# Transposing two context tiles after the keys, and the feed-forward activations by DMA

## What was changed

In the first stage the transposes of the next sequence's context tiles 0 and 1 stand right after the keys (before, tile 1 stood after the first value tile), and those of tile 2 after value tile 0. The transposes of the normalized queries move up by one place. VectorE takes the mapped keys in order of tile. The row statistics of the next queries are taken at sequence 1, and the normalization stays at sequence 2. The output weights are set up one quarter for each sequence of group 1, in a bank of the M ring, and the weight statistics go into group 2. In the second stage hq and uq are transposed by DMA on SyncE's queue into double-buffered tiles and no longer by TensorE with a ScalarE copy; the last step of hq moves from VectorE to ScalarE, behind the last Silu; gate and value get three pairs of banks; the output product moves behind the output projection; the loop is unrolled; two carrier instructions go; and woutT is loaded after the first DMA transpose.

```diff
+            WO_GROUP = SUM_GROUPS - 1
-                M_RING += [None] + [("v", r, j) for j in range(NT)]
+                M_RING += [("wo", r, 0)] + [("v", r, j) for j in range(NT)]
...
                             if turns:
                                 transpose_ctx(g, mode, r + 1, 0)
+                                if not opening:
+                                    transpose_ctx(g, mode, r + 1, 1)
                             pe.wait_ge(kt_ok, (b + 1) * KC)
                             mapped_keys(g, r, (0, 1))
-                            if not (first and r == 0):
+                            if not opening:
                                 kv(b - 1)
                             mapped_keys(g, r, (2,))
...
+                            if g == WO_GROUP:
+                                setup_weight("o", r, LATER_DONE + r)
+                            if g == SUM_GROUPS and r == 0:
+                                weight_sums()
                             for j in range(NT):
                                 values(g, r, j)
...
+                                elif j == 0 and turns:
+                                    transpose_ctx(g, mode, r + 1, 2)
...
-                            dve.wait_ge(kmap_mm, 2 * b + 1)
-                            for half in range(2):
-                                for j in range(NT - 1):
+                            for j in range(NT):
+                                dve.wait_ge(kmap_mm, 2 * b + 1 + j // 2)
+                                for half in range(2):
                                     kmap_out(b, r, j, half)
-                            dve.wait_ge(kmap_mm, 2 * b + 2)
-                            for half in range(2):
-                                kmap_out(b, r, NT - 1, half)
+                                if j == 1 and turns and not (first and r == 0):
+                                    lo_ctx(g, mode, r + 1, 1)
...
+                            if r == 1 and mode != "last":
+                                row_statistics(g + 1)
                             if r == 2 and mode != "last":
-                                layernorm(g + 1)
+                                normalize(g + 1)
...
-        UT, WO, OUT, QT = 0, 1, 6, 7
-        GV = ((2, 3), (4, 5))
+        WO, OUT = 0, 1
+        GV = ((2, 3), (4, 5), (6, 7))
...
-            for i in range(UN):
-                emit(i, i)
-            with eng.Fori(1, loop_to // UN) as k:
-                for m in range(UN):
-                    emit(k * UN + m, m)
-            for i in range(loop_to, NTILE + 3):
+            for i in range(NTILE + 3):
                 emit(i, i % UN)
...
+                    if active(i, 1):
+                        sp.wait_ge(hq_ok, i)
...
+                        sp.dma_start(hT[:, (m - 1) % 2], hq[:], transpose=True).then_inc(hT_ld[(m - 1) % 2], 16)
+                        if i == 1:
+                            sp.dma_start(woutT[:], wout_dram).then_inc(wout_ld, 16)
+                    if active(i, 2):
+                        for w in range(2):
+                            sp.wait_ge(uq_ok, (i - 2) * 2 + w + 1)
...
+                            sp.dma_start(uT[:, m % 2, 8 * w:8 * w + 8, :], uq[:, w * HID // 2:(w + 1) * HID // 2], transpose=True
+                                         ).then_inc(uT_ld[m % 2], 16)
...
+                    if active(i, 0):
+                        act.wait_ge(ln, (i + 1) * LN_STEPS)
+                        if not (isinstance(i, int) and i == 0):
+                            act.wait_ge(hT_ld[(m - 1) % 2], turned(i, m, 1, 1))
+                        nc.scalar.activation(hq[:], hround[:], ACT.Copy, bias=-ROUND).then_inc(hq_ok, 1)
```

More of the change, by code:

```diff
@@ L150, in flamingo_gated_layer @@
             KV_BANK = 6
-            SUM_BANK = M_BANKS[-1]
+            SUM_BANK = M_BANKS[0]
             ATTN_BANKS = (6, 7)
@@ L221, in wait_emptied @@
                 n = ring.index(job) - nb
-                if ring[n] is None:
+                if ring[n][0] == "wo" and (g if n >= 0 else g - 1) != WO_GROUP:
                     n -= nb
@@ L226, in wait_emptied, with groups @@
                     pe.wait_ge(*EMPTIED[kind](g if n >= 0 else g - 1, r, i))
-            def groups(eng, group):
+            def groups(group):
                 for g in range(SUM_GROUPS):
                     group(g, "sum")
-                yield
                 for g in range(SUM_GROUPS, GV_GROUPS):
@@ L404, in group @@
                                     load_tile(sp, t, t)
-                    for _ in groups(sp, group):
-                        pass
+                    groups(group)
                     store_attn(B - 2)
@@ L445, in group @@
                                 rstd(g + 1)
-                    for _ in groups(pool, group):
-                        pass
+                    groups(group)
                 @block.scalar
@@ L496, in denominators, with magnitudes, ternary_bf16 @@
                         last.then_inc(den_ok, 1)
[L498 to L507, removed]
+                    def magnitudes(g, r, chunks):
+                        for i in chunks:
+                            n = (g * GB + r) * SUM_PER_SLOT + i
+                            act.wait_ge(w_ld[n % 2], (n // 2 + 1) * 16)
+                            if n:
+                                act.wait_ge(asum_ok, n)
+                            nc.scalar.activation(ternb[:], w_stage[:, n % 2, :], ACT.Abs,
+                                                 accum_out=abs_sum[:, n:n + 1]).then_inc(asum_ok, 1)
+                    def ternary_bf16(g, r):
                         q = (g - SUM_GROUPS) * GB + r
@@ L517, in group @@
                             b = g * GB + r
+                            opening = first and r == 0
                             for c in range(KC):
+                                if r == 0 and not first:
+                                    hi_x(g, mode, c)
                                 act.wait_ge(kt_mm, b * KC + c + 1)
@@ L521, in group @@
                                                      bias=bias_col[:, 1, c:c + 1]).then_inc(kt_ok, 1)
-                                if r == 0 and not first:
-                                    hi_x(g, mode, c)
-                            if first and r == 0:
+                            if opening:
                                 setup_small()
@@ L531, in group @@
                                 hi_ctx(g, mode, r + 1, 0)
-                            if not (first and r == 0):
+                            if opening:
+                                for j in range(1, NT):
+                                    for m in range(2 * j - 2, 2 * j):
+                                        setup_weight("q", m, WV_DONE + m)
+                                    hi_ctx(g, mode, r + 1, j)
+                            else:
+                                if turns:
+                                    hi_ctx(g, mode, r + 1, 1)
                                 kv_copy(b - 1)
                                 denominators(b - 1)
[L535 to L540, removed]
+                                if g == WO_GROUP:
+                                    setup_weight("o", r, LATER_DONE + r)
+                                if mode == "sum":
+                                    magnitudes(g, r, range(SUM_PER_SLOT - 1))
+                                else:
+                                    ternary_bf16(g, r)
                                 if turns:
-                                    hi_ctx(g, mode, r + 1, j)
+                                    hi_ctx(g, mode, r + 1, 2)
+                                if mode == "sum":
+                                    magnitudes(g, r, range(SUM_PER_SLOT - 1, SUM_PER_SLOT))
                             if r == 0:
@@ L550, in group @@
                                     nc.scalar.activation(qmap[:, p, :], m_bank(("qmap", 0, p))[:, 0:GQ], ACT.Relu).then_inc(qmap_ok, 1)
-                            if first and r == 0:
-                                weights(g, mode, r)
+                            if opening:
+                                magnitudes(g, r, range(SUM_PER_SLOT))
                                 act.wait_ge(bv_ld, 16 * BV_LOADS)
@@ L558, in _ @@
                     act.wait_ge(small_ld, 16 * SMALL_LOADS)
-                    for _ in groups(act, group):
-                        for m in range(KC):
-                            setup_weight("o", m, LATER_DONE + m)
+                    groups(group)
                     kv_copy(B - 1)
@@ L669, in group @@
                             b = g * GB + r
+                            if r == 0 and not first:
+                                lo_x(g, mode, 0)
                             if b >= 2:
@@ L677, in group @@
                             if r == 0 and not first:
-                                for c in range(2, KC):
-                                    lo_x(g, mode, c)
+                                lo_x(g, mode, KC - 1)
```

(116 more changed lines are left out.)

90 lines of the change are left out of this document (34 added, 56 removed).

## The computation

```python
def block(x, ctx, mask):                       # x [32,100,512], ctx [32,361,512]
    n = layernorm(x)
    q, k, v = heads(n @ Wq.T + bq), heads(ctx @ Wk.T + bk), heads(ctx @ Wv.T + bv)
    q1, k1 = relu(q @ Wqf.T), relu(k @ Wkf.T) * mask
    kv = einsum('bhnf,bhne->bhfe', k1, v)
    att = einsum('bhmf,bhfe->bhme', q1, kv) / (einsum('bhmf,bhf->bhm', q1, k1.sum(2))[..., None] + 1e-8)
    x = x + tanh(g0) * (merge(att) @ Wo.T + bo)
    y = layernorm(x)
    h = y * rsqrt(mean(y * y) + 1e-5) * w_norm
    value, gate = split(act_quant8(h) @ ternary(w_gv).T)   # 2 x 2048
    u = value * silu(gate)
    return x + tanh(g1) * (y + act_quant8(u) @ ternary(w_out).T)
```

## Baseline

| what | us |
|---|---|
| median of 3 runs (lowest, highest) | 1387.06 (1381.27, 1388.92) |
| the profiled execution: its time, its span | 1384.72, 1382.3 |
| PE, DVE, ACT, POOL busy over the span | 1297.9, 839.1, 533.3, 190.0 |
| 60 to 960 us (first stage): PE, DVE busy | 861.4, 475.5 |
| 960 to 1020 us (between the stages): PE, DVE busy | 37.0, 35.2 |
| 1060 to 1350 us (feed-forward loop): PE, DVE, ACT busy, matmuls | 290.0, 256.8, 165.5, 1602 |

### One profiled run, no edit

One profiled execution on the slowest core, in us unless ns is written; L12 is line 12 of the kernel. 1 busy time (PEld: TensorE's weight loads), 2 busy tenths in 40 slices (PEclk: granted clock), 3 DMA queues, 4 the chain that ended last, 5 costly groups with the idle time before them and its releaser, 6 DMA issues. The chain is left out here.

```text
span 1382.3 us, 31148 instructions
## 1 busy us (share of the span) xinstructions
PE 1297.9 (94%) x13079; PEld 1013.0 (73%) x13079; DVE 839.1 (61%) x1521; ACT 533.3 (39%) x905; POOL 190.0 (14%) x229
## 2 busy tenths in 40 slices
PE   6998998899999999999999999999489999999997
PEld 5787887788888888889888888888345555555553
DVE  4246433663663574566366357446478888889884
ACT  3333443333233233233323332323145556556463
POOL 0000000000000000000000000000134544445441
PEclk9999999999999999999999999999789999999998
DMA  5142224312312232123232323211721111111110
GB/s 169 49 142 75 94 85 132 118 58 56 96 60 83 74 102 83 60 63 89 65 96 65 83 67 98 70 38 43 214 83 63 53 49 65 46 53 61 46 38 23
DMA packets 115970, 107.28 MB, mean 78 GB/s; under 512 B 56784, under 2 KB 81904, under 8 KB 115728
## 3 DMA queue, kind: packets, MB, share of 16 engines
q1 hardware_dynamic: 115568, 105.06, 24.9%
q10 hardware_dynamic: 288, 0.52, 0.2%
HBM read 79.87 MB, written 19.40 MB: 72 GB/s over the span
## 5 line engine op out<-in xcount | busy, mean ns | idle before, releaser
L1331 PE MATMUL fbank<-wgvT,hT 128*128 128x512 bf16 x800 | 186.3, 384 | 2.2 <-ACT hT L1137 1.4
L599 DVE TENSOR_TENSOR ctxT_lo<-bank,ctxT_hi 128x512 fp32r<-128x512 f32 (+1 forms) x96 | 63.3, 659 | 203.8 <-ACT ctxT_hi L473 203.6
L750 PE MATMUL m_banks<-ctxT_hi,wkT_hi 128*128 128x362 f32 x512 | 173.5, 339 | 14.0 <-DVE ctxT_lo L599 12.5
L651 DVE TENSOR_SCALAR kmap<-m_banks,mask_cur 128x512 f32<-128x512 f32 (+1 forms) x192 | 132.3, 745 | 69.2 <-PE m_banks L883 69.2
L751 PE MATMUL m_banks<-ctxT_lo,wkT_hi 128*128 128x362 f32 x512 | 169.8, 332 | 0.0
L752 PE MATMUL m_banks<-ctxT_hi,wkT_lo 128*128 128x362 f32 x512 | 169.5, 331 | 0.0
L520 ACT ACTIVATE kT<-m_banks,bias_col 128x361 f32<-128x361 f32 x128 | 71.8, 562 | 241.3 <-PE m_banks L752 241.3
L750 PE MATMUL m_banks<-wvT_hi,ctxT_hi 128*128 128x512 f32 (+1 forms) x384 | 160.7, 419 | 1.5 <-DVE kmap L651 0.9
L751 PE MATMUL m_banks<-wvT_lo,ctxT_hi 128*128 128x512 f32 (+1 forms) x384 | 152.9, 398 | 0.0
L752 PE MATMUL m_banks<-wvT_hi,ctxT_lo 128*128 128x512 f32 (+1 forms) x384 | 152.5, 397 | 0.0
L711 DVE TENSOR_TENSOR vones<-m_banks,bv_bc 128x512 f32<-128x512 f32 (+1 forms) x96 | 66.2, 691 | 133.1 <-PE m_banks L752 133.0
(11 more groups left out here) (139 smaller groups left out, 2095.9 us busy)
## 6 DMA issues: line engine op xcount, KB each, us to landing
ctx_nat<-in_ctx SPq DMA_DIRECT2D x32, 512.0 KB, 4.9
w_stage<-in_L_ffn_w_gv SPq DMA_DIRECT2D x32, 512.0 KB, 3.9
w_stage<-in_L_ffn_w_out SPq DMA_DIRECT2D x16, 512.0 KB, 4.2
ctx_nat<-in_ctx SPq DMA_DIRECT2D x32, 210.0 KB, 5.3
x_nat<-in_x SPq DMA_DIRECT2D x8, 800.0 KB
attn_scratch<-attn_sb SPq DMA_DIRECT2D x32, 200.0 KB, 2.9
w_stage<-attn_scratch SPq DMA_DIRECT2D x25, 256.0 KB, 2.9
w_stage<-in_x SPq DMA_DIRECT2D x25, 256.0 KB, 3.0
```

The source lines that it names most:

```text
L599: nc.vector.tensor_tensor(lo, t_bank(mode, ("ctx", r, j))[:].rearrange("p (c t) -> p c t", c=KC)[:, :, 0:n], hi.bitcast(F32), ALU.subtract ...
L651: nc.vector.tensor_scalar(kmap[0:n, kmap_tile(b, j), half * 512:(half + 1) * 512].rearrange("p (k f) -> p k f", k=2), m_banks[0:n, 2 * hal ...
L750: nc.tensor.matmul(out_, lh, rh, start=(k == 0), stop=False)
L1331: last = nc.tensor.matmul(bank[GV[j % 2][w]][:], hT[:, c, :], wgvT[:, c, w * HID + j * 512:w * HID + (j + 1) * 512], start=(c == 0), stop= ...
```

## Expected

TensorE was taken as busy 861.4 of 900 us in the first stage, VectorE as the second stage's limit at about 13.5 us per tile. The sum was 1387 - 18 (second stage) - 16 (first stage) = 1353 us, range 1332 to 1378 us.

## On the chip

The kernel now needs 3.4% less time.

The changed kernel takes 1338.06 us (median of 4 runs, 1336.87 to 1341.06), against 1386.45 us for the kernel before (4 runs, 1381.27 to 1388.92): a ratio of 0.9657, 95% interval 0.963 to 0.9684. The profiled execution has a span of 1336.7 us against 1382.3 us, so 45.6 us are to be found in the two traces. The kernel before was run again beside each set of experiments (medians 1383.84 us of 13 runs and 1383.91 us of 7), and their ratios go by those.

A forecast was written before the change was run, and what follows sets the result against it.

The forecast's parts named there:

- the likeliest case: Whole kernel: 1353 us, with a chance of 0.87 for faster by over 0.5%.
- the first stage: First stage: 16 us gained of 24 us, with new waits between.
- the mapped keys' 10.2 us mostly stay: First stage: TensorE's 10.2 us of waiting for the mapped keys would mostly remain.
- The order of the context tiles: First stage: two tiles of transposes cover the 7.8 us key-copy wait; earlier low parts cover much of ctxT_lo's 11.1 us.
- The output weights: First stage: spreading their set-up over a group hides some 5 us of hand-overs.
- TensorE's removed transposes: Second stage: TensorE needs 13.0 us instead of 14.5 us per tile; VectorE becomes the limit at about 13.5 us.
- its wait for GpSimd's power: Second stage: VectorE keeps this wait, 0.67 us in each tile.
- Filling and draining: Second stage's pipeline ends: open to DMA latencies, first transpose queues behind the weight load; 5 us lost.
- The loop's branches: End of the feed-forward loop: branches gave about 1 us.
- The DMA transpose staying hidden: Second stage: hT comes about 4 us after the last Silu's matmuls, behind about 6 us of TensorE work; little to spare.
- The way to a slower kernel: Second stage: each hT lands 4 us later than reckoned, a tile takes 15.3 us, kernel 1392 us; chance of slower 0.07.

## Afterwards

### Why the prediction was right, and where its terms were off

The main cause of the gain is that TensorE waits far less in the first stage: with the changed first stage alone the kernel took 1353.41 us against 1383.84 us, 30.4 us less, and the new second stage took another 15.4 us off, to 1338.06 us. In the traces the first stage ended 28.9 us earlier, and TensorE's listed waits in it fell from 37.6 to 12.2 us; the second stage gave 16.7 us.

**The whole.** The prediction was 1353 us with a range of 1332 to 1378 us; 1338.06 us lies in it, 15 us below the likeliest case. The sign and both sources were right, and the miss is nearly all in one term, the first stage.

**The first stage was taken at 16 us and gave 28.9 us in the traces.** Alone it gave 30.4 us, of which some 3.8 us lie in the second stage, whose program was the same (see the clock below). The step that failed is "the mapped keys' 10.2 us mostly stay" (TensorE's wait for VectorE to empty the banks of the mapped keys), together with taking two thirds of the other waits. The mapped keys' wait fell to 1.4 us. It had come seven times, once for each group in which VectorE did statistics, a wait for GpSimd's power and normalization in one block of 6 us. Moving the statistics one sequence up breaks this block: with them alone moved back the kernel took 1350.27 us, 12 us more, and the wait was 12.2 us again. The change listed this move, and the prediction gave it no price. The move isn't free: twice the statistics stand idle 5.9 us for the load of the queries, and TensorE waits 5.9 us in all for the attention rows behind them. So the 12 us aren't all waits: the listed waits rose by 6.4 us, and the rest goes with TensorE's granted clock, below.

**The order of the context tiles** was credited with the waits for the copy of the keys and for the low part of a transposed context tile, 7.8 and 11.1 us. The two waits were the right ones, and the size was too small: with the old order back the kernel took 1365.11 us, 27 us more, both waits were back (9.6 and 12.5 us), and the second stage began 25.1 us later. The two moves don't simply add up: put back singly they cost 25.1 and 10.5 us of the first stage's time, 35.6 us, and the whole changed first stage brought 28.9 us. That both delay TensorE in part by the same lag of VectorE and ScalarE is likely and not shown. The wait named after VectorE's low part was in truth ScalarE's program order: tile 2's high part stood behind a magnitude pass that idled 2.4 to 3.7 us for a weight load. The order of the tiles and the place of that pass were put back together, so their shares are open.

**The output weights** were to save 5 us. With them set up in one piece again the second stage started 5.6 us later; the times (1344.05 against 1338.06 us) have overlapping intervals, though each of the four runs lies above the changed kernel's.

**TensorE's removed transposes** make it no longer the limit: right. VectorE was named as the next limit at 13.5 us for each tile; it is, at 13.83 us. That it is VectorE was shown by taking GpSimd's power between the two halves of the rounding of u: VectorE's next operation got 0.80 us longer beside the second half and its wait 0.28 us shorter, the tile grew by 0.46 us, and the kernel took 1352.83 us. Its work was sized well (212.6 us busy in the 240 us from 1060 to 1300, which are 17.35 tiles: 12.25 us each, where 12.2 was worked out). The error is its wait for GpSimd's power, taken as 0.67 us and measured as 0.95 us: with TensorE out of the way VectorE reaches the power sooner, while GpSimd is still in its 2.2 us of rounding. So the tile gained 0.65 us and not 1.0.

**Filling and draining** were priced at 5 us lost; they gained about 3.6 us. From the second tile's output on, 20 tiles at 0.65 us make 13.1 us of the 16.7 us, the last three tiles 3.3 us, and filling came out even (0.3 us). Up to the first gate and value product the new stage takes 13.4 us and the old one 12.1 us, so the first DMA transpose does cost 1.3 us there. A higher granted clock goes the other way. The second tile's twelve matmuls of the output projection took 5.2 us in the kernel before, at the lower level (1.2 GHz, 0.43 us apart) and behind 3.9 us of idle time. In the changed kernel they took 3.0 us, mostly at the upper level (2.4 GHz, 0.23 us apart) and right behind 9 us of gate and value products. That the second stage came out near the forecast, 16.7 against 18 us, is luck in part: a gain for each tile put too high and a loss at the ends that didn't come cancelled.

**TensorE's clock** had no term. It moves single times by some us: the old second stage took 390.4 us behind the old first stage and 386.6 us behind the new one, with the granted clock of the third 10 us at 0.72 and 1.00. With the statistics moved back, four of TensorE's five waits of 1.66 us behind 300 us were each followed by a stretch at a lower clock (0.83 three times, 0.91 and 0.92 once), which the changed kernel doesn't have there. So the figures from single edits hold to a few us, and not better.

**The loop's branches** were to give 1 us. With only the loop unrolled the ratio was 0.9989, interval 0.9967 to 1.0012: nothing that can be measured.

**The DMA transpose staying hidden** was right: hT, the transposed activations, landed in 2.4 us where 2.5 was taken, TensorE waited 0.3 us in each tile for it, and VectorE's pace covers that. The way to a slower kernel, an hT 4 us late, didn't come. The sum given for it was 1 us off: 1387 + 20 - 16 is 1391 us and not 1392.

### What to carry to other kernels

When an engine is 96% busy, go through its remaining waits one by one and ask which instruction of the releasing engine ran late and what stood ahead of it in that engine's program: here a pass that idled for a load, and a 6 us block of side work, cost the bottleneck engine over 20 us. Count how often a wait comes: seven waits in eight groups point at something that happens once in a group but the last. And when the bottleneck is relieved, the next engine's waits can grow (here from 0.67 to 0.95 us in each tile), so its old wait isn't its price in the new loop. Before moving work up, look when its input lands: the statistics moved up stood idle 5.9 us for a load, twice.

### What the runs showed of the hardware

- A VectorE tensor_scalar of 128x512 fp32 takes 546 ns, and 1351 ns when a GpSimd tensor_scalar of 128x1024 started 0.04 us ahead of it. Letting VectorE wait for the power behind both halves of the rounding costs 0.28 us of idle time; putting the power between them cost 0.80 us in y.
- TensorE's granted clock can fall behind a wait of 1.66 us: with the statistics moved back it was 0.83 in the 10 us stretches from 480, 590 and 710 us, right behind such waits, about a third of each stretch at the lower of its two levels (1.2 GHz and not 2.4 GHz). It needn't: behind those at 381, 497 and 613 us of the kernel before it stayed at 0.97 or more.
- A DMA transpose within SBUF lands in 2.4 us for 128x512 bf16 and in 2.8 us for 128x1024, so twice the data costs 0.4 us. The second stage's DMA share went from 0.15 to 0.39 with three such transposes for each tile, and plain loads beside them still landed in 2.9 to 3.2 us.
